# A Mamba block and a hashed expert FFN over four sequences: where the second normalisation's sums are formed, and when gates, powers and filler products run

## The diff under test

In jobs 0 and 1 the statistics of the second normalisation leave VectorE. ScalarE copies the `wo` product in four pieces that also sum their rows, scales the sums to a negative mean, and squares the pieces around it with a row sum; GpSimd makes the inverse root with one small operation less than before. `silu(z)` of sequences 2 and 3 moves into the visit that does the FFN's SiLU for jobs 0 and 1, with one load of the SiLU table for both. The powers (`fac2`) of jobs 0 to 2 are put ahead of a drive. Steps of job 2 move ahead in the last sequence, `x1` and `x1b` of job 2 get a buffer of their own (`xin[:, 1]`), and job 2's `x1b` moves behind the last unit. Four groups of zero products (8, 8, 8 and 2) are taken out.

```diff
 EARLY = {
-           10: [("hot", 8)], 11: [("hot", 8)], 12: [("bias", 0)], 13: [("z0", 1), ("z1", 1)],
-           39: [("fo0", 0)], 40: [("fo1", 0), ("fo2", 0)], 41: [("bt", 0)]},
+           12: [("bias", 0)], 13: [("z0", 1), ("z1", 1)],
+           37: [("fo0", 0)], 38: [("fo1", 0), ("fo2", 0)], 41: [("bt", 0)]},
...
+PROJ_LATER = {
+    "PE": {0: ["u0a"], 1: ["u0b"], 2: ["u1a", "u1b"], 4: ["xd"], 7: ["dt0", "dt1"], 10: ["z0", "z1"]},
+    "ACT": {2: ["u"], 5: ["xd"], 7: ["sp"]},
...
 FFN = {
-    "PE": {3: ["wo"], 8: ["tr2"], 10: ["s0", "s1"], 11: ["g0", "g1"], ...
-    "ACT": {5: ["wo"], 7: ["xn2"], 8: ["tr2"], 10: ["s"], 12: ["g"], 14: ["eu"], 17: ["fo"]},
-    "DVE": {-8: ["y0"], 0: ["y1"], 5: ["ln2"], 22: ["bt"]},
-    "POOL": {6: ["fac2"], 8: ["x1b"], 14: ["hs"]},
+    "PE": {3: ["wo"], 7: ["tr2"], 10: ["s0", "s1"], 12: ["g0", "g1"], ...
+    "ACT": {4: ["wo"], 5: ["sq"], 6: ["xn2"], 7: ["tr2"], 10: ["s"], 12: ["g"], 14: ["eu"], 17: ["fo"]},
+    "DVE": {-8: ["y0"], 0: ["y1"], 22: ["bt"]},
+    "POOL": {8: ["x1b"], 14: ["hs"]},
...
 TAIL = {
-    "PE": {1: [("wo", 2)], 2: [("hot", 8), ("bt", 1)], 4: [("tr2", 2)], 5: [("s0", 2), ("s1", 2)], 6: [("g0", 2), ("g1", 2)],
-           8: [("eu0", 2), ("eu1", 2)], 9: [("wo", 3)], 10: [("fo0", 2)], 11: [("fo1", 2), ("fo2", 2)], 12: [("tr2", 3)],
+    "PE": {1: [("wo", 2)], 2: [("bt", 1)], 3: [("tr2", 2)], 4: [("s0", 2), ("s1", 2)], 6: [("g0", 2), ("g1", 2)],
+           7: [("eu0", 2), ("eu1", 2)], 9: [("wo", 3), ("fo0", 2)], 10: [("fo1", 2), ("fo2", 2)], 12: [("tr2", 3)],
...
-    "POOL": {2: [("fac2", 2)], 7: [("x1b", 2)], 8: [("hs", 2)], 10: [("fac2", 3)]},
+    "POOL": {7: [("hs", 2)], 10: [("fac2", 3)]},
 LAST = {
-    "PE": [..., ("bt", 2), ("hot", 2), ("tr2", 4), ("hot", 4), ("sh", 4), ...
+    "PE": [..., ("bt", 2), ("tr2", 4), ("hot", 4), ("sh", 4), ...
-    "POOL": [("fac2", 4), ("x1b", 3), ("x1b", 4)],
+    "POOL": [("x1b", 2), ("fac2", 4), ("x1b", 3), ("x1b", 4)],
...
+AHEAD_OF_DRIVE = {N * (j + 1) + (6 if j < LATE - 1 else 2): [("fac2", j)] for j in range(LATE)}
...
         yield ("unit", u)
+        if engine == "POOL":
+            yield from AHEAD_OF_DRIVE.get(u, [])
+            yield ("drive", u)
...
+                    if j in SUMMED:
+                        pool.wait_ge(squares_ok, CH * (j + 1))
+                        link(nc.gpsimd.tensor_scalar(inv2[:, b, :], squares[:, j, :], 1.0 / D, EPS, ALU.mult, ALU.add))
+                        link(tt(out=inv2[:, b, :], in0=inv2[:, b, :], in1=k_mhalf[:, b, :], op=ALU.pow))
+                        tt(out=shift2[:, b, :], in0=inv2[:, b, :], in1=mean_neg[:, j, :], op=ALU.mult).then_inc(fac2_ok, 1)
+                        continue
...
+                elif s == "sq":
+                    act.wait_ge(x1_ok, b + 1)
+                    act.wait_ge(sums_ok, (CH - 1) * (b + 1))
+                    fn(mean_neg[:, b, :], sums[:, b, :], ACT.Identity, scale=-1.0 / D).then_inc(mean_neg_ok, 1)
+                    act.wait_ge(mean_neg_ok, b + 1)
...
+                    for c in range(CH):
+                        fn(xn2[:, c, :], x1[:, c, :], ACT.Square, bias=mean_neg[:, b, c:c + 1],
+                           accum_out=squares[:, b, c:c + 1]).then_inc(squares_ok, 1)
...
                 elif s == "wo":
...
+                    if b in SUMMED:
+                        for c in range(CH):
+                            ins = fn(x1[:, c, :], m[:, c * D:(c + 1) * D], ACT.Identity, accum_out=sums[:, b, c:c + 1])
...
                 elif s == "s":
...
-                        if hf == 1:
+                        if hf == 1 and b + 2 > LATE:
                             exp_set()
                         act.wait_ge(hs1_ok, 2 * b + hf + 1)
                         act.sem_inc(freed[k], 1)
+                    if b + 2 <= LATE:
+                        for hf in range(HALF):
+                            silu_z(hf, b + 2)
+                        exp_set()
```

More of the change, by code:

```diff
@@ L38 @@
 FLOOR, RESET = 1e-28, 1e32
+SUMMED = (0, 1)
 ON_POOL, LATE_POOL = (1, 5, 10, 13), (1, 5, 9, 13)
@@ L57 @@
     "PE": {0: [("dt1", 0)], 4: [("cols2", 0)], 5: [("tr1", 2)], 9: [("tr1", 3)],
-           10: [("hot", 8)], 11: [("hot", 8)], 12: [("bias", 0)], 13: [("z0", 1), ("z1", 1)],
-           39: [("fo0", 0)], 40: [("fo1", 0), ("fo2", 0)], 41: [("bt", 0)]},
[2 rows of a table added]
     "DVE": {42: [("bt", 0)]},
     "ACT": {0: [("tr1", 1)], 1: [("sp1", 0)], 3: [("u", 1)], 4: [("cols2", 0)], 5: [("tr1", 2), ("diag", 0)], 9: [("tr1", 3)], 11: [("xres", 0)],
-            12: [("bias", 0)], 13: [("e2h", 0)], 14: [("z", 1)], 16: [("xres", 1)], 33: [("xres", 2)], 40: [("fo", 0)], 48: [("xres", 3)]},
+            12: [("bias", 0)], 13: [("e2h", 0)], 14: [("z", 1)], 16: [("xres", 1)], 33: [("xres", 2)], 39: [("fo", 0)], 48: [("xres", 3)]},
     "POOL": {2: [("wdt1", 0)], 43: [("x1b", 1)]}, "SP": {42: [("store", 0)]},
@@ L68 @@
 PROJ = {
-    "PE": {0: ["u0a"], 1: ["u0b"], 2: ["u1a", "u1b"], 5: ["xd"], 6: ["z0", "z1"], 8: ["dt0", "dt1"]},
+    "PE": {0: ["u0a"], 1: ["u0b"], 2: ["u1a", "u1b"], 4: ["xd"], 6: ["z0", "z1"], 8: ["dt0", "dt1"]},
     "ACT": {2: ["u"], 5: ["xd"], 6: ["z"], 8: ["sp"]},
@@ L74 @@
 }
+PROJ_LATER = {
+    "PE": {0: ["u0a"], 1: ["u0b"], 2: ["u1a", "u1b"], 4: ["xd"], 7: ["dt0", "dt1"], 10: ["z0", "z1"]},
+    "ACT": {2: ["u"], 5: ["xd"], 7: ["sp"]},
+    "DVE": {},
+    "POOL": {10: ["wdt0"], 12: ["wdt1"]},
+    "SP": {6: ["bc_out"]},
+}
 FFN = {
[4 rows of a table removed]
+    "PE": {3: ["wo"], 7: ["tr2"], 10: ["s0", "s1"], 12: ["g0", "g1"], 13: ["eu0", "eu1"], 16: ["fo0", "fo1", "fo2"], 21: ["bt"]},
+    "ACT": {4: ["wo"], 5: ["sq"], 6: ["xn2"], 7: ["tr2"], 10: ["s"], 12: ["g"], 14: ["eu"], 17: ["fo"]},
+    "DVE": {-8: ["y0"], 0: ["y1"], 22: ["bt"]},
+    "POOL": {8: ["x1b"], 14: ["hs"]},
     "SP": {22: ["store"]},
@@ L195, in order @@
         for c in range(1, SEQS):
-            ahead += [(s, 0 if c == 1 and s[0] == "z" else c) for s in PROJ[engine].get(u - N * (c - 1), []) if (s, c) != ("u", 1)]
+            ahead += [(s, 0 if c == 1 and s[0] == "z" else c) for s in (PROJ if c == 1 else PROJ_LATER)[engine].get(u - N * (c - 1), []) if (s, c) != ("u", 1)]
         behind = []
@@ L274, in build @@
             sb(n, [128, SEQS, CH]) for n in ("both", "inv1", "scale_r", "shift_r", "inv2"))
+        sums, squares, mean_neg = (sb(n, [128, len(SUMMED), CH]) for n in ("sums", "squares", "mean_neg"))
         shift2, k_eps = sb("shift2", [128, SEQS, CH]), sb("k_eps", [128, SEQS, CH])
@@ L296, in build @@
         res = sb("res", [128, 2, CH, D])
+        x1_of, x1b_of = ([xin[:, 1] if j == LATE - 1 else v[:, :, :] for j in range(JOBS)] for v in (x1, x1b))
         yacc = ps("yacc", [128, T])
@@ L312, in build @@
         end_ok, end_pool_ok, decay_at_ok, cols2_ok, diag_ok, route_ok, wout_ok = sem("end_ok"), sem("end_pool_ok"), sem("decay_at_ok"), sem("cols2_ok"), sem("diag_ok"), sem("route_ok"), sem("wout_ok")
+        sums_ok, mean_neg_ok, squares_ok = sem("sums_ok"), sem("mean_neg_ok"), sem("squares_ok")
         stat1_ok, mv1_ok, fac1_ok, facr_ok, stat2_ok, mv2_ok, fac2_ok, var1_ok = (
@@ L516, in _ @@
                         c_multiply(g - 1)
-                    if g + LEAD < UNITS:
-                        unit(g + LEAD)
+                elif s == "drive":
+                    if b + LEAD < UNITS:
+                        unit(b + LEAD)
                 elif s == "fac1":
@@ L531, in _ @@
                     cs = slice(chunks(j).start, chunks(j).stop)
-                    pool.wait_ge(mv2_ok, chunks_to(j))
+                    if j in SUMMED:
[4 more added lines that the diff above has]
+                        continue
+                    pool.wait_ge(mv2_ok, chunks_to(j) - CH * len(SUMMED))
                     link(tt(out=inv2[:, b, cs], in0=mv2[:, b, cs, 1], in1=k_eps[:, b, cs], op=ALU.add))
@@ L549, in _ @@
                     pool.wait_ge(x1_ok, j + 1)
-                    if 1 <= j <= LATE:
-                        pool.wait_ge(res_ok, j)
-                    if j == JOBS - 1:
+                    if j in (1, LATE):
+                        pool.wait_ge(res_ok, 1 if j == 1 else LATE - 1)
+                    if j in (LATE - 1, JOBS - 1):
                         pool.wait_ge(xn2_ok, chunks_to(j))
-                    tt(out=x1b[:, cs, :], in0=x1[:, cs, :], in1=bias_tok[:, :].unsqueeze(1).broadcast_to([128, len(chunks(j)), D]),
+                    tt(out=x1b_of[j][:, cs, :], in0=x1_of[j][:, cs, :], in1=bias_tok[:, :].unsqueeze(1).broadcast_to([128, len(chunks(j)), D]),
                        op=ALU.add).then_inc(x1b_ok, 1)
@@ L754, in _ @@
                     act.sem_inc(freed[k], 1)
+                elif s == "sq":
[3 more added lines that the diff above has]
+                    act.wait_ge(mean_neg_ok, b + 1)
+                    if b >= 1:
+                        act.wait_ge(xT_ok, b)
+                        act.wait_ge(hs_ok, 2 * b)
+                    for c in range(CH):
```

(26 more changed lines are left out.)

## The program it belongs to

```python
x = x + mamba(_layernorm(x))      # mamba has its own layer norm and adds its own input once more
x = x + ffn(_layernorm(x))        # this is the "second normalisation" of the text
# mamba: u, z = split(norm(x) @ W_in); u2 = silu(conv(u)); dt, B, C = project(u2); dt = softplus(...)
def step(h, inp):                                    # 256 channels x 16 states, 512 steps
    dt_t, B_t, C_t, u_t = inp
    h = exp(dt_t[..., None] * A) * h + (dt_t * u_t)[..., None] * B_t[:, None, :]
    return h, einsum('ben,bn->be', h, C_t)
y = (ys + u2 * D_param) * silu(z);  out = y @ W_out
# ffn: shared = silu(xf @ sw1 + sb1) * (xf @ sw3 + sb3) @ sw2 + sb2
#      two experts of eight for each token, chosen by its index; gelu between their two products
#      ((shared + experts / 2) / 2)
```

## Where the time went without the edit

| what | value |
|---|---|
| median of 3 runs | 268.66 us (267.91 to 268.95) |
| profiled execution, own time | 267.87 us |
| its span | 266.1 us |
| TensorE busy | 243.5 us (92%) |
| VectorE busy | 236.0 us (89%) |
| GpSimd busy | 224.3 us (84%) |
| ScalarE busy | 206.3 us (78%) |
| mean granted TensorE clock | 0.998 of full |
| products with a matrix of zeros (`hot`, L884), from 60 to 245 us | 48 records, 5.7 us |
| by the chain of work that ended last | PE 36%, ACT 17%, POOL 17%, DVE 13%, issue 9%, DMA 6% |

### Its profile

How to read it: one execution, slowest core, us unless ns; L and a number is a source line. 1 busy time by engine, 2 the same in 40 slices (tenths; PEclk the granted TensorE clock), 3 DMA queues, 4 the chain that set the end, 5 groups by cost and what they waited for, 6 DMA issues and landing times.

```text
span 266.1 us, 3227 instructions
## 1 busy us (share of the span) xinstructions
PE 243.5 (92%) x912; PEld 144.4 (54%) x912; DVE 236.0 (89%) x313; ACT 206.3 (78%) x353; POOL 224.3 (84%) x151
## 2 busy tenths in 40 slices
PE   5896999899999999679999999969999689988994
PEld 4682443347343454234544545425588368777993
DVE  3888899999999999989999997899999998999330
ACT  2359679999696959999897679999995799879152
POOL 5372999999999989999999996999979999996120
PEclk9999999999999999999999999999999999999999
DMA  6656998067986000479680004597931000000011
GB/s 142 171 137 216 354 387 316 12 206 205 354 249 250 1 0 10 168 253 346 195 305 0 0 10 155 164 284 273 313 119 34 5 1 2 0 0 2 2 39 39
DMA packets 25376, 38.06 MB, mean 143 GB/s; under 512 B 1727, under 2 KB 8692, under 8 KB 25358
## 3 DMA queue, kind: packets, MB, share of 16 engines
q1 hardware_dynamic: 25104, 37.72, 43.9%
q0 software_dynamic: 96, 0.07, 0.2%
q10 hardware_dynamic: 158, 0.07, 0.1%
HBM read 36.54 MB, written 1.31 MB: 142 GB/s over the span
## 4 chain that ended last, share of the span: by engine, by line
PE 36%; ACT 17%; POOL 17%; DVE 13%; issue 9%; DMA 6%; SPq 0%; ACTq 0%; POOLq 0%; DVEq 0%
PE yacc L867 15%; POOL drive L480 10%; DVE decay L1117 7%; ACT decay L597 6%; PE bank L921 5%; DMA bcbc<-bc_scratch 4%; POOL hcp L505 3%; ACT L636 2%; ACT L582 2%; PE bank L948 2%; DVE h_sb L1117 2%; PE bank L991 2%; DMA xin<-in_L_attn_x_dram 2%; ACT gz L617 1%; PE bank L1040 1%
## 5 line engine op out<-in xcount | busy, mean ns | idle before, releaser
L480 POOL TENSOR_TENSOR drive<-wdt,bcbc 128x1024 f32<-128x1024 f32 x63 | 147.5, 2364 | 8.2 <-DMA bcbc<-bc_scratch 4.6
L867 PE MATMUL yacc<-hc,ident 128*128 128x512 f32 (+1 forms) x240 | 90.7, 511 | 1.7 <-DVE yg L1086 1.7
L1117 DVE TENSOR_TENSOR_SCAN decay<-decay,drive 128x512 f32<-128x512 f32 x74 | 86.6, 1214 | 1.9 <-ACT decay L597 0.9
L597 ACT ACTIVATE decay<-dt,a_neg 128x512 f32<-128x512 f32 x96 | 61.8, 679 | 12.1 <-DVE hc L1146 7.5
L867 PEld LDWEIGHTS yacc<-hc,ident 128*128 128x128 f32 x240 | 44.3, 190 | 37.5 <-issue 29.7
L1146 DVE TENSOR_TENSOR hc<-decay,bcbc 128x1024 f32<-128x1024 f32 x37 | 45.3, 1224 | 1.1
L505 POOL TENSOR_TENSOR hcp<-h_sb,bcbc 128x1024 f32<-128x1024 f32 x16 | 37.8, 2361 | 2.2 <-DVE h_sb L1117 1.6
L602 ACT ACTIVATE decay<-dt,a_neg 128x256 f32<-128x256 f32 x64 | 26.6, 462 | 8.0 <-DVE hc L1146 5.8
L1117 DVE TENSOR_TENSOR_SCAN h_sb<-decay,drive 128x512 f32<-128x512 f32 x26 | 30.3, 1206 | 0.9 <-POOL drive L480 0.9
L867 PE MATMUL yacc<-hcp,ident 128*128 128x512 f32 (+1 forms) x80 | 30.2, 509 | 0.3 <-POOL hcp L505 0.3
L582 ACT ACT_TABLE_LOAD x18 | 23.1, 1283 | 1.3
(11 more groups left out here) (163 smaller groups left out, 335.7 us busy)
## 6 DMA issues: line engine op xcount, KB each, us to landing
bcbc<-bc_scratch SPq DMA_DIRECT2D x64, 512.0 KB, 6.7
xin<-in_L_attn_x_dram SPq DMA_DIRECT2D x8, 128.0 KB, 3.9
w_e<-in_L_ffn_w_dram SPq DMA_DIRECT2D x2, 512.0 KB
out_dram<-res SPq DMA_DIRECT2D x6, 128.0 KB, 2.4
w_s<-in_L_ffn_sw_dram SPq DMA_DIRECT2D x3, 128.0 KB
w_in<-in_L_attn_W_in_dram SPq DMA_DIRECT2D x1, 256.0 KB, 4.5
bc_scratch<-small SPq DMA_DIRECT2D x4, 64.0 KB, 1.6
out_dram<-res SPq DMA_DIRECT2D x3, 64.0 KB, 2.1
```

Source lines behind the costliest of these rows:

```text
L480: ins = nc.gpsimd.tensor_tensor(out=by_state(drive[:, g % DRIVES], states), in0=wdt[:, b % 2, hf, t0:t0 + size].unsqueeze(1).broadcast_to( ...
L597: fn(kept(r), dt[:, b % 2, hf, :], ACT.Exp, scale=a_neg[:, hf, n:n + 1]).then_inc(decay_ok, 1)
L867: ins = mm(y, ident[:, :], by_state(product(g), states)[:, i], start=(first and i == 0), stop=(last and i == states - 1))
L1117: v.tensor_tensor_scan(hs_row[k], kept(r), drive[:, g % DRIVES, k], 0.0, ALU.mult, ALU.add).then_inc(scan_ok, 1)
```

## A guess before measuring

The prediction took VectorE, narrowly ahead of nearly full GpSimd and TensorE, to bound the kernel: 268.7 - 2.4 (statistics cut) - 0.5 (last sequence) - 0.1 (zero products and end) = 265.7 us, range 263.4 to 268.3 us.

## Measured

Change in run time: +1.8%.

The changed kernel takes 273.23 us (272.56 to 275.65, 4 runs) against 268.81 us of the kernel before (267.91 to 269.30, 4 runs): ratio 1.0185, 95% interval 1.0116 to 1.0254. The medians part by 4.42 us, 1.6%. The profiled execution took 272.9 us with a span of 271.0 us; before it was 267.87 and 266.1. The forecast was 265.7 us.

What follows compares the result with a forecast made beforehand.

Steps and rivals of the forecast that it cites:

- VectorE leads: While the units run, VectorE is narrowly the busiest of three nearly full engines: 63.73 of 65 us from 75 to 140 us.
- VectorE's cut: Jobs 0 and 1: statistics and aggregates leave VectorE, 1.76 us a job; 1.2 counted a job, 2.4 us together.
- a full GpSimd: From 75 to 140 us GpSimd, busy 62.48 of 65 us, stops VectorE's gain about a microsecond further on.
- The last sequence: Job 2's x1b, 1.27 us, leaves GpSimd's pace-setting list; equally full VectorE lets about half through, 0.5 us.
- ScalarE's bill: Jobs 0 and 1: squares and summing copies add some 3.5 us a job, two table loads go; about 1 us more, within slack.
- The way to the other side: Joint SiLU visit blocks decays over 5 us; VectorE idles over 2 us in both jobs, 270.5 us; slower: chance 0.09.
- The zero products: They fill TensorE where it is not the tightest; 0.1 us counted for them and for the end.

## Review

### Why the prediction was wrong

**The main cause.** The time rose by 4.42 us because steps were moved in lists that are executed in order, not because of the new work on ScalarE. With three moves undone and the statistics, the joint SiLU visit (the FFN's SiLU and `silu(z)` in one), the powers of jobs 0 and 1 ahead of a drive and the removal of the zero products kept, the kernel took 267.88 us, 5.35 us less than the change as made and 0.55% less than the kernel before (ratio 0.9945, 0.9917 to 0.9973). The largest of the three is one line: TensorE's xd product of sequence 1 (the one from which dt, B and C come) a unit earlier. Undone alone it gave back 3.35 us (269.88 us). The other two, undone alone, gave 2.3 us (270.91: dt, tr2 and output products moved ahead of VectorE's gate, its product of `yacc` with `silu(z)`) and 1.0 us (272.22: the order of the last sequence). These differences are between series in which the kernel before itself moved by 0.9 us. The place of each loss rests on the traces, where the delay went with the move: units 2 to 10 lost 2.37 us and with xd put back nothing (-0.06), the wait of 3.80 us at the gate was gone with the products back behind it, and units 48 to 63 lost 2.04 us and with the old order of the last sequence 0.45.

**The step that failed.** The prediction priced the change by what leaves each engine's total of busy time, and gave the moved steps no price at all. It also said that VectorE leads; from 140 to 200 us its own rows have TensorE ahead, 57.67 us against 56.91, and the longest wait for TensorE arose there. Beyond these totals it said of TensorE only that the zero products fill it "where it is not the tightest". But at the places where steps were moved the others waited for TensorE. With xd early it stood idle 2.61 us for a PSUM bank at 46.7 us and then ran at half clock for 3.4 us, so that VectorE's gate waited 2.05 us; with dt, tr2 and output products early VectorE waited 3.80 us for `yacc` at the gate after unit 40 (1.29 us before).

**VectorE's cut** was expected to bring 1.2 us a job, and where the statistics left the list it did: from the scan end before it to its own, units 22 and 38 took 2.24 us in place of 3.44. That the number fits is luck. The prediction began at 1.76 us and took the rest off for a full GpSimd; the trace of before shows that the statistics and the aggregates overlap, so there never was more to gain:

```profile
95.58 0.87 DVE L1070 BATCH_NORM_STATS2 stat<-bank 128x6 f32<-128x128 f32 x4
96.37 0.36 DVE L1073 BATCH_NORM_AGGREGATE mv<-stat 128x2 f32<-128x6 f32 x4
```

In the next units it was given back. From unit 10 to 48 the changed kernel lost 0.62 us instead of gaining 2.4. With the three moves undone it gained only 0.45, as VectorE then waited 0.96 and 1.52 us for decays behind the joint visit. With z of sequences 2 and 3 in a SiLU visit of its own again as well, it took 268.52 us (ratio 0.9977, 0.9949 to 1.0004): VectorE waited 2.5 us for TensorE at the gate instead. GpSimd, which the prediction named as the next engine in line, took its part at two places and not by its total: the powers of jobs 0 and 1, put ahead of a drive, make the scans of units 24 and 40 start late, about 0.5 us each in all seven traces that have them there (unit 24's drive ready at 103.63 us and its scan at 103.67 with the three moves undone). TensorE at the gate and ScalarE's visits took the rest.

**The last sequence** was expected to bring 0.5 us and cost 2.04 by the scan ends, of which 0.78 came back behind unit 63. The prediction saw x1b leave GpSimd's list. It did not see that the powers, 1.83 us, now stand ahead of the drive of unit 52, nor that ScalarE's visits, moved one unit ahead, make the decays of units 55 and 58 late.

**ScalarE's bill** was too high: about 2.3 us a job instead of 3.5, from 1.56 us for four squares, 1.12 for four summing copies in place of one of 0.60, and 0.19 for the mean. (Eight at 478 ns in place of that copy would be 3.2, not 3.5.) Two loads of 1.28 us a job were saved as forecast, so ScalarE did not gain 1 us a job but lost 0.3; its slack, called 8 to 9 us in each stretch, was 9.4, 7.1 and 8.3. The Trainium skill ("ScalarE: Activation LUTs", What ACT_TABLE_LOAD costs) gives 1283 ns for a load, which the trace shows too, and about 1380 ns of drain with each switch; here none is seen, and the measurement decides: with the three moves undone a decay ends at 115.94 us, the load starts at 115.96, and the next function at 117.25.

**The way to the other side** that the prediction named, scans starved by the joint visit, is real, but a side cost: 0.96 and 1.52 us, and only once the product dt, and with it ScalarE's softplus visit, stood closer to that visit. Kept apart, the z steps cost no less: from unit 10 to 48 the kernel with the three moves undone gained 0.45 us with the joint visit and lost 0.81 without it (267.88 and 268.52 us, intervals that overlap). That the time rose, as this way had it, is therefore no proof of it. **The zero products** were rightly small: with xd put back alone the clock stayed at full from 46.2 to 52.3 us though they were left out, and the fall in the changed kernel, at 49.1 us, lies ahead of the first of them in the kernel before (61.8 us).

### What to carry to other kernels

Where several engines run lists in order and are all nearly full, price each moved step by itself: whose buffer does it take, what stands between it and the next handover, and what has to wait behind it. The saving on the busiest engine is an upper bound; look up the next handover on its path (here the gate that waits for `yacc`) and see whether the other side is ready. When a wait names one releaser, count the units through: it may be the one that came last by chance.

### What the runs showed of the hardware

In the changed kernel a single idle piece of 2.61 us on TensorE was followed by the half clock (0.50 granted, 1.2 of 2.4 GHz) from 49.1 to 52.5 us, while with xd put back the pieces were 0.31 and 0.57 us and the clock stayed at full. The two other kernels that left xd early and the gap open show the same piece and the same fall. Zero products in the gap, 2.62 us of them, kept the clock at full and were worth 1.6 us at unit 10, about 2.0 by the medians. The Trainium skill ("TensorE: Matmul & The Clock Gate", Terms) puts the penalty at the time at the low clock times the share of pulses lost. By that an estimate is 3.4 us times one half, 1.7 us; the traces' 1.6 us at unit 10 agrees.

A half clock does not always cost that much. In the profiled execution of the kernel with the three moves undone and the SiLU visits apart it was granted in three other places,

```profile
28.70:32.10 3.40, 3.40 (x5) 1.51 (x5) 2.47 (x3) 1.57 (x3) 3.37 (x3) 0.50 1.02 302
114.00:117.50 3.50, 3.50 (x5) 1.35 (x4) 2.49 (x3) 3.25 (x5) 3.50 (x3) 0.51 0.93 249
209.60:213.00 3.40, 2.89 (x7) 2.35 (x8) 3.40 (x4) 2.90 (x7) 3.40 (x2) 0.50 0.00 0
```

and around the first and the last the scans lost nothing (units 1 to 4 stay at a delay of 1.85 us against the kernel before, units 52 to 58 at 2.01); behind the second, unit 27 lost 0.42 us. These falls are not what makes that execution longer than its median (269.86 against 268.52 us): its first unit had already ended 1.82 us later than in the kernel before, ahead of all three. They also differ from execution to execution. The first follows an idle piece of 2.07 us on TensorE that stands in all eight traces, at about 24 to 28 us, and only two of them show a fall behind it; the second follows one of 2.53 us, and three other traces have pieces of 2.14 to 2.38 us at that place with no fall. The third stands at shorter pieces, 1.37 and 0.95 us; with the joint visit kept there are such pieces too (1.38 and 0.94), with no fall. So the same idle piece is followed by the half clock in one execution and not in another, and one trace does not tell; what decides it stays open.
